# Loading and splitting layer 0's projection weights in the last expert chunks instead of at the transformer's start

## The edit

In the last eight expert chunks SyncE loads five parts of layer 0's weights (two row blocks of wqkv, two of w1, and wo) into two raw buffers, behind the stores of the expert rows. In the last loop pass of the experts, written out for ScalarE, ScalarE makes each high half by a scaled copy at the end of a chunk, and VectorE each rest behind the chunk's bias. The halves lie at fixed places above what the scan uses, and the transformer takes them from there. From its start the loads and the splits of wqkv, wo and w1 are gone, on VectorE and on GpSimd. w2 is still loaded there; it is split near the end of turn 0, its high half by ScalarE and its rest by VectorE, as layer 1's parts are in turns 1 to 6. Layer 1's first part is loaded into the staging buffer without a wait.

```diff
+def first_weights(nc):
+    at, half = FIRST_AT, {}
+    for name, shape in (("wqkv", [P, KD, 3 * INNER]), ("w1", [P, KD, W1_COLS]), ("wo", [P, HC, D])):
...
@@ experts, sync
+        def first_load(j):
+            if j >= 2:
+                sp.wait_ge(first_split, j - 1)
+            done, k = first_in[j % 2], j % 2
+            if j < 2:
+                sp.dma_start(first_raw[k][:, :], A["L1_ffn_wqkv"][0].rearrange("(k p) n -> p k n", p=P)[:, k, :]).then_inc(done, 16)
...
             store(u)
+            if 0 <= u - (CPE * E - 8) < len(FIRST):
+                first_load(u - (CPE * E - 8))
@@ experts, scalar
-        with act.Fori(0, NI) as i:
+        def first_halves(j):
+            act.wait_ge(first_in[j % 2], FIRST_LOADED[j])
+            hi, lo, raw = FIRST[j]
+            nc.scalar.activation(hi, raw, ACT.Copy, scale=W_SCALE).then_inc(first_hi, 1)
...
+                if tail and c:
+                    first_halves(c - 1)
+        with act.Fori(0, NI - 1) as i:
+            body(i)
+        body(NI - 1, tail=True)
@@ experts, vector
+        def first_rest(j):
+            dve.wait_ge(first_hi, j + 1)
+            hi, lo, raw = FIRST[j]
+            nc.vector.scalar_tensor_tensor(lo, raw, W_SCALE, hi, ALU.mult, ALU.subtract).then_inc(first_split, 1)
...
+                if tail and c:
+                    first_rest(c - 1)
@@ transformer, sync
-        for k in range(KD):
-            load_qkv(0, k, raw_qkv[k][:, :], wqkv_in)
-        load_wo(0, raw_wo[:, :, :], wo_w1_in)
-        for k in range(KD):
-            load_w1(0, k, raw_w1[k], wo_w1_in)
         load_w2(0, raw_w2, w2_in)
-        sp.wait_ge(wo_w1_ready, WO_STEPS + W1_STEPS)
@@ transformer, gpsimd, turn 0
-                split_on_pool(nc.gpsimd, flat(wo[0][0][:, :, :]), flat(wo[0][1][:, :, :]), flat(raw_wo[:, :, :]), wo_w1_ready, 0)
...
-                for k in range(KD):
-                    split_on_pool(nc.gpsimd, w1[0][0][:, k, :], w1[0][1][:, k, :], raw_w1[k][:, :], wo_w1_ready, WO_STEPS + 3 * k)
@@ transformer, scalar
-                if b == BEATS and 1 <= n <= 6:
+                if b == BEATS and n <= 6:
                     next_hi(n)
@@ transformer, vector
-                split_here(dve, V, [(w2[0][0][r, c, :], w2[0][1][r, c, :], raw_w2[r, c, :]) for r, c in w2_rows], w2_ready, 0)
...
-            if 1 <= n <= 6:
+            if n <= 6:
                 next_lo(n, 0)
...
-        dve.wait_ge(wqkv_in, 16 * KD)
-        split_here(dve, V, [(wqkv[0][0][:, k, :], wqkv[0][1][:, k, :], raw_qkv[k][:, :]) for k in range(KD)], wqkv_ready, 0)
```

More of the change, by code:

```diff
@@ L507, in number_subs @@
                        mem["slot_consts"][:, NSUB + SUB:].unsqueeze(2).broadcast_to(wide), ALU.mult).then_inc(mem["in_sub_ready"], 1)
+def first_weights(nc):
+    at, half = FIRST_AT, {}
+    for name, shape in (("wqkv", [P, KD, 3 * INNER]), ("w1", [P, KD, W1_COLS]), ("wo", [P, HC, D])):
+        half[name] = []
+        for h in ("hi", "lo"):
+            half[name].append(nc.alloc_sbuf_tensor_at(f"{name}_{h}0", shape, F16, offset=at))
+            at += -(-2 * shape[1] * shape[2] // 32) * 32
+    return half, [nc.alloc_sbuf_tensor_at(f"first_raw{q}", [P, 3 * INNER], F32, offset=FIRST_RAW_AT + 12 * INNER * q) for q in range(2)]
 def experts(nc, ctx, mem, A):
@@ L545, in experts @@
     NI = E // 2
+    first, first_raw = mem["first_weights"], mem["first_raw"]
+    first_in, first_hi, first_split = [sem(f"first_in{q}") for q in range(2)], sem("first_hi"), sem("first_split")
+    assert nc.sbuf_base <= FIRST_RAW_AT
+    flat = lambda a: a.rearrange("p k n -> p (k n)")
+    FIRST = [[h[:, k, :] for h in first["wqkv"]] + [first_raw[k][:, 0:3 * INNER]] for k in range(KD)]
+    FIRST += [[h[:, k, :] for h in first["w1"]] + [first_raw[k][:, 0:W1_COLS]] for k in range(KD)]
+    FIRST += [[flat(h[:, :, :]) for h in first["wo"]] + [first_raw[0][:, 0:HC * D]]]
+    FIRST_LOADED = [16, 16, 16 + 16 * len(W1_PARTS), 16 + 16 * len(W1_PARTS), 32 + 16 * len(W1_PARTS)]
     blk = ctx.enter_context(nc.Block())
@@ L570, in store @@
             sp.dma_start(yv[u], yout[u % 2][:, :, :]).then_inc(y_stored[u % 2], 16)
+        def first_load(j):
[4 more added lines that the diff above has]
+                sp.dma_start(first_raw[k][:, :], A["L1_ffn_wqkv"][0].rearrange("(k p) n -> p k n", p=P)[:, k, :]).then_inc(done, 16)
+            elif j < 4:
+                w1_rows = A["L1_ffn_w1"][0].rearrange("(k p) n -> p k n", p=P)[:, k, :]
+                for o, frm, size in W1_PARTS:
+                    sp.dma_start(first_raw[k][:, o:o + size], w1_rows[:, frm:frm + size]).then_inc(done, 16)
+            else:
+                sp.dma_start(first_raw[k][:, 0:HC * D].rearrange("p (k n) -> p k n", k=HC),
+                             A["L1_ffn_wo"][0].rearrange("(k p) n -> p k n", p=P)).then_inc(done, 16)
         biases(0)
@@ L668, in _, with body @@
         act.sem_inc(h_ready, 3)
-        with act.Fori(0, NI) as i:
+        def first_halves(j):
+            act.wait_ge(first_in[j % 2], FIRST_LOADED[j])
+            hi, lo, raw = FIRST[j]
+            nc.scalar.activation(hi, raw, ACT.Copy, scale=W_SCALE).then_inc(first_hi, 1)
+        def body(i, tail=False):
             for c in range(CB):
@@ L1138 @@
 W_BACK = 1.0 / W_SCALE
+FIRST_RAW_AT, FIRST_AT = 188672, 201216
 def attention_places(nc, ctx, mem):
@@ L1181, in transformer @@
     half = lambda n, s: [sb(f"{n}_{h}", s, F16) for h in ("hi", "lo")]
-    wqkv = [half(f"wqkv{l}", [P, KD, 3 * INNER]) for l in layers]; wo = [half(f"wo_a{l}", [P, HC, D]) for l in layers]
-    w1 = [half(f"w1f{l}", [P, KD, W1_COLS]) for l in layers]; w2 = [half(f"w2f{l}", [P, FK, D]) for l in layers]
+    first = mem["first_weights"]
+    wqkv = [first["wqkv"], half("wqkv1", [P, KD, 3 * INNER])]; wo = [first["wo"], half("wo_a1", [P, HC, D])]
+    w1 = [first["w1"], half("w1f1", [P, KD, W1_COLS])]; w2 = [half(f"w2f{l}", [P, FK, D]) for l in layers]
     stage = sb("stage", [P, 3 * INNER])
@@ L1218, in transformer @@
           [hh_raws[c % 2][:, :] for c in range(FK)]]
-    raw_qkv = [over(f"raw_qkv{k}", f"qkT{k}", [P, 3 * INNER]) for k in range(KD)]
-    raw_wo = over("raw_wo", "hh_hi", [P, HC, D], skip=2 * C2)
-    raw_w1 = [over("raw_w1_0", "hh_hi", [P, W1_COLS], skip=2 * C2 + 4 * HC * D), over("raw_w1_1", "stage", [P, W1_COLS])]
+    assert nc.sbuf_base <= FIRST_AT
     raw_w2 = over("raw_w2", "on", [P, FK, D])
@@ L1232, in transformer @@
     cst_in, cst_ready = mem["cst_in"], sem("tr_cst_ready")
-    wqkv_in, wo_w1_in, w2_in, stage_in = sem("wqkv_in"), sem("wo_w1_in"), sem("tr_w2_in"), sem("stage_in")
-    wqkv_ready, wo_w1_ready, w2_ready, next_ready = sem("wqkv_ready"), sem("wo_w1_ready"), sem("w2_ready"), sem("next_ready")
-    WO_STEPS, W1_STEPS, NEXT_STEPS = 3, 6, 3 * 5 + 4
+    w2_in, stage_in = sem("tr_w2_in"), sem("stage_in")
+    beta_ready, w2_ready, next_ready = sem("beta_ready"), sem("w2_ready"), sem("next_ready")
+    NEXT_STEPS = 3 * 5 + 4
     hs_step, xn_step = mem["hs_step"], sem("xn_step")
@@ L1274, in transformer @@
     HALVES = ((0, 0), (0, 1), (1, 0))
[L1276 to L1290, removed]
     flat = lambda a: a.rearrange("p k n -> p (k n)")
@@ L1299, in next_parts @@
         st = lambda k, size: stage[:, 0:size].rearrange("p (k n) -> p k n", k=k)
+        if n == 0:
+            return 16 * 4, [tuple(flat(a[rows, c, :]) for a in (*w2[0], raw_w2)) for rows, c in w2_rows]
         if n < 6:
@@ L1414, in body @@
                 pool.wait_ge(qkv_done, 12 * (n + 1))
-            if n == 0:
-                pool.wait_ge(wo_w1_in, 16 * (1 + 2 * len(W1_PARTS)))
-                split_on_pool(nc.gpsimd, flat(wo[0][0][:, :, :]), flat(wo[0][1][:, :, :]), flat(raw_wo[:, :, :]), wo_w1_ready, 0)
             if n + 1 >= NP_:
@@ L1578, in body @@
             if att is not None:
-                if n == 0:
-                    pe.wait_ge(wqkv_ready, 2 * KD)
                 if n == NP_:
@@ L1608, in body @@
                     ffn_down(f, 1, b - 2, b - 1)
[L1609 to L1612, removed]
+                if b >= BEATS:
                     project(n, b - BEATS)
@@ L1619, in body @@
                 if n == 0:
-                    pe.wait_ge(wo_w1_ready, WO_STEPS + W1_STEPS)
-                    pe.wait_ge(wqkv_ready, 2 * KD + 2)
+                    pe.wait_ge(beta_ready, 2)
                 else:
@@ L1663, in next_hi @@
             loaded, parts = next_parts(n)
-            act.wait_ge(stage_in, loaded)
+            act.wait_ge(stage_in if n else w2_in, loaded)
             for hi, lo, raw in parts:
-                S(hi, raw, ACT.Copy, scale=W_SCALE).then_inc(next_ready, 1)
+                S(hi, raw, ACT.Copy, scale=W_SCALE).then_inc(next_ready if n else w2_ready, 1)
         def squares(n):
@@ L1822, in next_lo @@
             loaded, parts = next_parts(n)
-            dve.wait_ge(next_ready, 3 * n - 2 + (n == 6))
-            if n == 6:
+            if n == 0:
+                dve.wait_ge(w2_ready, 2)
+            else:
```

(16 more changed lines are left out.)

## What the kernel has to compute

```python
# x: 16 x 256 x 256
x = x + expert_ffn(gated_recurrence(x))        # 8 experts, top 2, capacity slots
def _layer(x, wqkv, qs, ksc, wo, lg, lb, w1, b1, w2, b2):
    h = shift_token(x)
    q, k, v = split(h @ wqkv)                  # 256 x 1536
    q, k = rotary_xpos(l2norm(q) * qs, l2norm(k) * ksc)
    x = x + local_attention(q, k, v) @ wo      # 512 x 256, windows of 128
    h = layernorm(shift_token(x)) * lg + lb
    a, g = split(h @ w1 + b1)                  # 256 x 1364
    return x + (a * gelu(g)) @ w2 + b2
x = x + layers_0_and_1(scan(x))
```

## Where the time went without the edit

| | |
|---|---|
| median of 3 runs | 2391.27 us (2388.53 to 2393.88) |
| profiled execution, its own time | 2391.53 us |
| its span | 2389.7 us |
| TensorE busy | 2119.5 us (89%) |
| VectorE busy | 1795.1 us (75%) |
| ScalarE busy | 1083.6 us (45%) |
| GpSimd busy | 672.2 us (28%) |

### Its profile

One profiled execution on the slowest core, in us unless ns is written; L12 is line 12 of the kernel. 1 busy time (PEld: TensorE's weight loads), 2 busy tenths in 40 slices (PEclk: granted clock), 3 DMA queues, 4 the chain that ended last, 5 costly groups with the idle time before them and its releaser, 6 DMA issues.

```text
span 2389.7 us, 56108 instructions
## 1 busy us (share of the span) xinstructions
PE 2119.5 (89%) x22090; PEld 1386.2 (58%) x22090; DVE 1795.1 (75%) x5458; ACT 1083.6 (45%) x3152; POOL 672.2 (28%) x540
## 2 busy tenths in 40 slices
PE   6888888884999999679669999999999999999996
PEld 5777777773788888433245454555454554545552
DVE  5555555556777776579679888889888898888894
ACT  2333333331223332145446556666555565555662
POOL 0000000003232230354164432334432344423340
PEclk9999999999999999789879999999999999999998
DMA  3000000011324231333200000000000000000000
GB/s 149 12 12 10 12 12 10 12 47 36 78 84 122 81 90 38 94 116 95 71 14 1 14 10 13 13 1 13 1 5 1 19 14 19 10 14 19 15 19 18
DMA packets 64036, 84.34 MB, mean 35 GB/s; under 512 B 14565, under 2 KB 52025, under 8 KB 63785
## 3 DMA queue, kind: packets, MB, share of 16 engines
q1 hardware_dynamic: 57256, 63.65, 8.6%
q0 software_dynamic: 6528, 17.25, 2.5%
HBM read 59.38 MB, written 21.50 MB: 34 GB/s over the span
## 4 chain that ended last, share of the span: by engine, by line
PE 36%; DVE 9%; ACT 3%; issue 2%; POOL 1%; DMA 0%; SPq 0%; DVEq 0%; POOLq 0%
PE bank L1486 10%; PE bank L1459 9%; PE bank L1560 4%; PE bank L1502 4%; PE bank L1536 2%; DVE pr L1797 2%; PE bank L1549 2%; DVE pr L1810 2%; DVE pr L1809 2%; PE bank L1515 1%; PE bank L1529 1%; PE bank L1527 1%; ACT qkT L1708 1%; DVE pT L1815 1%; POOL xn_raw L1389 1%
## 5 line engine op out<-in xcount | busy, mean ns | idle before, releaser
L677 ACT ACTIVATE gelu<-p_h,b 128x360 f32<-128x360 f32 x192 | 107.8, 562 | 273.4 <-PE p_h L618 262.6
L1404 POOL TENSOR_TENSOR qk_rows<-qk_rows,rs 128x512 f32<-128x512 f32 x128 | 162.1, 1272 | 142.7 <-DVE rs L1768 140.7
L1797 DVE CUSTOM_DVE_ANT_0 pr<-bank,mask 128x128 f32<-128x128 f32 (+1 forms) x512 | 158.2, 349 | 46.3 <-PE bank L1529 45.2
L241 ACT ACTIVATE t_f<-p_f 128x32 f32<-128x32 f32 x256 | 50.6, 198 | 268.1 <-PE p_f L169 268.1
L1409 POOL TENSOR_TENSOR qk_rows<-qk_rows,rn 128x512 f32<-128x512 f32 x128 | 164.5, 1318 | 24.0 <-ACT rn L1702 24.0
L750 POOL DMA_INDIRECT rin<-h_rows,tok x72 | 108.8, 1511 | 205.7 <-PE p_t L604 168.2
L506 POOL TENSOR_TENSOR in_sub<-in_sub,slot_consts 128x1152 f16<-128x1152 f16 (+1 forms) x2 | 8.1, 4064 | 560.5 <-DVE in_sub L498 560.5
L1385 POOL TENSOR_TENSOR xn_raw<-x 128x512 f32<-128x512 f32 x16 | 20.3, 1268 | 499.9 <-DVE x L1834 499.9
L304 DVE SCALAR_TENSOR_TENSOR keep<-t_f,cell 128x32 f32<-128x32 f32 x256 | 49.4, 193 | 147.3 <-ACT t_f L241 147.3
L1459 PE MATMUL bank<-wqkv_hi,hs_hi 128*128 128x512 f16 x384 | 146.4, 381 | 13.2 <-DVE wqkv_lo L1282 13.2
L634 PE MATMUL p_y<-w_hi,hid_hi 128*120 128x256 f16 x576 | 157.0, 273 | 0.0
(11 more groups left out here) (311 smaller groups left out, 6958.6 us busy)
## 6 DMA issues: line engine op xcount, KB each, us to landing
w_raw<-in_L_ffn_W SPq DMA_DIRECT2D x16, 1024.0 KB, 9.4
expert_rows<-yout SPq DMA_DIRECT2D x24, 360.0 KB, 3.1
xt<-in_xT_tb SPq DMA_DIRECT2D x4, 1024.0 KB, 9.8
h_rows<-rows SPq DMA_DIRECT2D x32, 128.0 KB, 1.7
xr<-in_x_rows SPq DMA_DIRECT2D x8, 512.0 KB, 5.6
x_kept<-x SPq DMA_DIRECT2D x16, 256.0 KB, 3.1
x_chunk<-x_kept SPq DMA_DIRECT2D x16, 256.0 KB, 2.7
out_features<-x SPq DMA_DIRECT2D x16, 256.0 KB, 2.2
```

What stands on the lines that cost most here:

```text
L677: nc.scalar.activation(gelu[u % 3][:, :], p_h[u % 3][:, :], ACT.Gelu, bias=b1[c // CPE][:, j:j + 1], scale=1.0 / E_SCALE).then_inc(gelu_re ...
L1404: nc.gpsimd.tensor_tensor(t, t, rs[m % 2][:, :], ALU.add).then_inc(added, 1)
L1797: last = V.tensor_tensor_reduce(out=pr[g][b % 3][:, i:j], in0=bank[S_BANKS[g]][:, i:j], in1=mask[:, i:j], scale=-1.0, scalar=3e38, op0=ALU ...
```

## Timing with the edit

Faster: a run takes 1.0% less time than it did.

| | before | after |
|---|---|---|
| median | 2390.78 us (2388.53 to 2393.88, 4 runs) | 2366.66 us (2363.84 to 2370.16, 4 runs) |
| profiled execution | 2391.53 us | 2370.16 us |
| its span | 2389.7 us | 2368.4 us |
| GpSimd busy | 672.2 us | 649.4 us |

The ratio is 0.9899, with a 95% interval of 0.9887 to 0.991: 24 us faster (21.5 to 27). The profiled execution of after was the slowest of its four, so the two traces differ by 21.3 us; the same turn of layer 1, which the change doesn't touch, takes 73.0 us in one trace and 74.6 in another, and seven such turns add up to between 511.5 and 515.4 us over the five traces here, which moves a whole run by a few us.

The account below looks back on a forecast made before the run. It took the path to run through TensorE's wait for wqkv and VectorE's scaling in turn 0's beats. From 2391 us, -11 - 8.5 + 0.5 = -19 gave 2372 us, range 2366 to 2380.

Parts of the forecast that it names:

- The start: Transformer's start: the first product would wait only for GpSimd's fills, not layer 0's wqkv, 1178.5 to 1167.5, removing 11 us.
- The beats: Turn 0's beats: without GpSimd's splits holding up VectorE's scaling of the probabilities, up to 10.5 us less, counted as 8.5.
- twelve pairs: Turn 0's beats: the dozen pairs of scalings on the path would take 12 x 0.46 = 5.5 us without GpSimd's splits.
- the discount: Turn 0's beats: TensorE's own beat becomes the limit, so 8.5 us counted of up to 10.5.
- The experts' end: Last expert chunks: the five parts' copies and splits, about 13 us on two engines, cost next to nothing on the path.
- w2: End of turn 0: the w2 split there may cost 0.5 us.

## Looking back

### Why the prediction was right in its direction, and where its sizes were off

The main cause of the measured 24 us (2390.78 to 2366.66, ratio 0.9899, 0.9887 to 0.991) is twofold, in nearly equal parts: TensorE no longer waits for the load and the split of wqkv at the transformer's start, and GpSimd no longer splits wo and w1 while VectorE scales the probabilities of turn 0. With wqkv alone put back the kernel took 2378.4 us, with wo and w1 alone 2378.98. The prediction, 2372 us in a range of 2366 to 2380, named both. Turn 0 is the transformer's first pair of sequences; its beats are the eight steps of attention in it.

- **The start: right.** It forecast 11 us, from a first product at 1178.5 to one at 1167.5. The product now comes 1.31 us behind GpSimd's first fill and came 12.23 behind it before: 10.9 us. In the trace it starts at 1168.2, since the whole block begins 0.6 us later.
- **The beats: the mechanism right, the size low.** It read GpSimd's splits as holding up VectorE's scaling, for up to 10.5 us, and counted 8.5 because TensorE's beat would become the limit; it gave no row for the 2 us between. The step that missed is that count: the beats fell from 43.3 to 32.6 us, 10.7. TensorE did come to hold more of the beats, and by more than 2 us: its part of the chain of waits through them rose from 12.0 to 17.8 us. But VectorE's part fell by more than 10.5, from 26.3 to 11.1. The scalings on it went from 16.2 to 3.6 us, not to the 5.5 of twelve pairs, since only seven and eight of its two forms were left on the chain, and other work of VectorE went from it with them. That the outcome is close to the 10.5 before the discount is luck: two errors of opposite sign. The mechanism itself was tested: with the splits of wo and w1 alone back on GpSimd the beats took 42.9 us and the scaling of 128 x 128 probabilities averaged 1016 ns instead of 281; with wqkv alone put back they took 31.5.
- **The clock did not make the beats slow.** TensorE's granted clock was 0.50 from 1214 to 1230 us before and 1.00 from 1208 us on after. But VectorE was busy for all of those 16 us before, so it did not wait for TensorE; a scaling after, in a stretch at 0.50 without GpSimd, took 0.28 us; and with the wqkv wait put back TensorE started its products at 0.50 and the beats were still short.
- **How GpSimd held VectorE.** A scaling from SBUF to SBUF (the on-chip memory that both engines work on) that takes 0.27 us alone lasted 3.82 us beside a GpSimd instruction of 3.73 us and ended 0.09 us behind it, fourteen times as long where the prediction read up to ten; VectorE's instructions that read PSUM, where TensorE's products land, kept 346 to 349 and 550 ns with GpSimd busy or idle. The Trainium skill's page "SBUF — State Buffer", section "Who interferes with whom", says that VectorE in a mode that uses two ports shares one pair with GpSimd, and: "Whoever issues first gets the shared pair for the whole instruction". The trace agrees: a scaling that began 0.27 us behind a GpSimd instruction of 2.64 us ended 0.08 us behind it. That the pair is what was contended for was read from this pattern; no run changed the form of the scaling alone.
- **The experts' end: right.** It expected next to nothing on the path. Over the last chunks, with all five copies on ScalarE and splits on VectorE (14.6 us of work, 13 forecast), the outputs are 102.10 us apart, against 102.11 before.
- **w2: wrong in sign.** It charged 0.5 us for the split at the end of turn 0 and overlooked what leaving the old place frees. There the split ran beside GpSimd's eight normalisations, which lie on the path: 9.61 us before, 8.04 after, and 9.62 with that split alone put back. Turn 0 gained 1.3 us by the move, by the traces alone, as the time of one run does not resolve it. The same page and section of the Trainium skill say that an instruction of VectorE with two SBUF inputs also contends with a GpSimd instruction that reads SBUF; the trace agrees, since w2's two rests, of that kind, took 3.40 us there and 1.9 us where GpSimd is idle.

In turn 0 the terms forecast 19 us and gave 22.3: about 11 from the start, 10.7 from the beats, and 0.8 from the stretch between. The 21.7 us by which the two traces differ at the end of turn 0 lie within the interval of the measured gain, 21.5 to 27 us.

### What to carry to other kernels

Work on GpSimd is not free because GpSimd is idle: before giving it something beside a VectorE stretch that is on the path, look whether VectorE's SBUF-to-SBUF instructions there are many times longer than their shortest, and whether they end where GpSimd's do. When a stall is taken from an engine, do not count the stalled instructions alone: other work of that engine leaves the chain of waits too, and work of the engine behind it enters (here 15.1 us of VectorE left in all and 5.8 us of TensorE came). Weights of a later stage can be prepared in an earlier one that is bound by TensorE; whether there is room shows as the idle time of the other engines in front of TensorE's products, here 31.6 us of VectorE's.

### What was not expected of the hardware

In these traces the granted clock of TensorE went with what another engine did to it. With GpSimd's splits in the beats it was 0.50 (1.2 GHz) from 1214 to 1230 us, while VectorE was busy without a gap and TensorE for 4.41 of 6 and 5.21 of 10 us; without them it was 1.00 (2.4 GHz) from 1208 us on; with the splits of wo and w1 alone put back it was 0.50 again, from 1202 to 1214 us. It is not the splits alone: the faster kernel still has one stretch at 0.50 in its first beats, from 1202 to 1208 us.
